# A decoder's second cross attention: heads on strips of 32 rows, four heads at a time, with a new order of scores, turns and values

## The chip, the cores and the metric

The kernel runs as one program on the 8 cores of one Trainium2 chip. A core has a matrix engine (TensorE, in the rows PE, its weight loads PEld), a vector engine (VectorE, DVE), a scalar engine (ScalarE, ACT), GpSimd (POOL) and an engine that issues DMAs (SyncE, SP). They run at the same time, each through its own instructions in order, and wait for one another on semaphores. TensorE writes into PSUM, 8 banks of 128 rows by 512 float32 columns; the others read it. The metric is the device time of the slowest core in microseconds (us).

## What is computed

A decoder of two layers over x of shape (4, 256, 128); core c takes 128 of the 1024 tokens for what is done per token. Layer 0 is self attention, cross attention and a mixture of 8 experts; layer 1 is a differential self attention, the second cross attention (x1), and again experts. The part that is changed is x1, with 16 heads of 8 columns:

```
q = x @ Wq.T
k = concatenate([x_text @ Wk.T, x @ Wk.T], axis=1)
v = concatenate([x_text @ Wv.T, x @ Wv.T], axis=1)
scores = einsum('bhnd,bhkd->bhnk', q, k) / sqrt(d)
first = tanh(gate) * ones_like(scores[..., :1])
rest = softmax(scores[..., 1:], axis=-1)
out = einsum('bhnk,bhkd->bhnd', concatenate([first, rest], axis=-1), v)
out = layernorm(out.astype(bfloat16)) * ln_g + ln_b
out = out @ Wp.T + bp
```

The context has 64 tokens, of which the first takes the gate, so a softmax runs over 63 + 256 = 319 keys (`X1K`). A core has 128 queries.

## The kernel before

The program is written by hand: `order()` (L182) yields the steps of the whole kernel in one list, and each engine's block runs through that list and emits its own part of each step (`scores`, `exps`, `turn`, `values` and so on). So the list sets the order on every engine at once. `Banks` (L248) gives each product a PSUM bank from a named ring of banks and makes TensorE wait until the bank's last reader is done: `SCORES` are banks 0 to 2, `TURNS` 3 and 4, `OUTS` 5, `REST` 6 and 7. MATMULs in float32 stand in the trace as two records per product ("x2" is one product).

The x1 stage goes head by head. The normalized tokens are turned (L521) and copied behind the context's columns into `XC` (L867). `x1_query` and `x1_keys` are one full-size product each; the queries of all heads are negated and scaled by VectorE into `q_neg` (L1395), and the keys copied by ScalarE into `x1_keys`. For each head `mask_` (L1148) makes a copy of the queries in which the rows of the other heads are zero, `QB[:, s, 0:P]`. Then, a round for each head (`attention`, L80):

- `scores`: one product of 128 rows by 319 columns into a bank of `SCORES` (L508).
- `exps`: VectorE takes the least of each row. It does so with `tensor_tensor_reduce` (L1165), which also writes the sum of the scores and a constant into `x1_spare`, that nobody reads; a second instruction reads out the minimum. ScalarE exponentiates from PSUM into `PR` (L893), with that minimum as bias.
- `turn`: two heads behind, three transposes of 128 columns into a bank of `TURNS` (L566), copied to `PT` by VectorE for even heads (L1186) and by ScalarE for odd ones (L867).
- `values`: when four heads are turned, 12 products of 32 output rows, four heads side by side, accumulate in bank 5 (L508, `PS<-PT,x_vals`), and ScalarE copies the sums to `x1_or`. The unused columns of `x1_vals` are ones, which gives the softmax's divisor.

`x1_back` turns the sums back (L817), `x1_heads` divides (L1408, L1409) and adds the first key's part, and `x1_out` goes on to the output product, behind which the last normalization and the experts (f1) follow. The names that the trace prints leave out numbers: `x_keys` is `x1_keys`, `PS<-of_second` products with the identity, some of which only keep TensorE busy (`stay_busy`, `d1_fill`).

The differential self attention (d1) ahead of it already works on strips: four heads, each on 32 of the 128 rows, and a product takes 32 rows of both operands (`d1_up`, `d1_down`: L508 `PS<-QB,d_qs` and `PS<-QB,d_k`). Its projections `d1_project` make such a layout with products into 16 output rows, and `d1_masks_` (L1127) forms the columns that mask and scale rows.

## Time and profile before

| | us |
|---|---|
| three runs | 198.46, 198.27, 198.01; median 198.27 |
| the profiled execution | 198.22 |
| its slowest core, first to last instruction | 196.4 |
| its quickest core | 193.4 |
| x1, from the query product to the start of the last values | 147.72 to 171.23 |

Over the span of 196.4 us TensorE is busy 87%, VectorE 61%, ScalarE 43% and GpSimd 23%; the DMAs are over by 60 us. How to read a row of a timeline: start, duration from the first to the end of the last of the merged instructions, engine, line of the kernel, operation, what is written and read with its shape, count, and in brackets how long the engine sat idle before it and for whom. A window's row has its bounds and length, then busy time and count of PE, PEld, DVE, ACT and POOL, the granted clock of TensorE as a share of 2.4 GHz, the DMA share and GB/s. A queued instruction can start before the one ahead of it has ended.

### The profile page before, as it was taken

Reading aid. Unit: us, or ns where it says so; the run is one execution under the profiler, and the core shown is the slowest. Engines: PE = TensorE matmul, PEld = TensorE weight load, DVE = VectorE, ACT = ScalarE, POOL = GpSimd, SP = SyncE. Lnnn points to the kernel's source line nnn. Section 1 sums busy time; section 2 is a strip of 40 time slices with the busy share of each in tenths; the row PEclk is TensorE's granted clock in tenths of the full one; section 3 lists DMA queues with packets and bytes.
Section 4 is the critical chain, followed back from the end, with each engine's and each line's share of the span. In section 5 each row is a group of like instructions: output and inputs, shape, how many; then the busy total and the mean of one; then the engine's idle time right before and its main releaser. Section 6 shows DMA issues by size and latency. Waiting matters only on the chain.

```text
span 196.4 us, 4350 instructions; the slowest of 8 cores (193.4 to 196.4 us)
## 1 busy us (share of the span) xinstructions
PE 171.0 (87%) x1596; PEld 128.2 (65%) x1596; DVE 119.2 (61%) x408; ACT 84.7 (43%) x207; POOL 45.0 (23%) x67
## 2 busy tenths in 40 slices
PE   7839997986899989898999999999789899678991
PEld 7628875865469988797755433334776566567991
DVE  0483799881767467565398768612266865443743
ACT  2164567875144941240402574567003655415220
POOL 8167097100200101288580000000031000010001
PEclk9996999999999999999999999999999999999998
DMA  4900746006940000000000000000000000000000
GB/s 138 258 7 3 258 172 224 2 3 220 324 194 3 2 0 0 3 3 0 2 3 0 0 5 0 0 3 2 0 0 0 3 0 2 3 0 3 0 0 13
DMA packets 1284, 9.11 MB, mean 46 GB/s; under 512 B 240, under 2 KB 496, under 8 KB 752
## 3 DMA queue, kind: packets, MB, share of 16 engines
q1 hardware_dynamic: 1264, 8.84, 13.5%
q8 instruction: 13, 0.21, 0.5%
q14 instruction: 7, 0.06, 0.1%
HBM read 8.77 MB, written 0.07 MB: 45 GB/s over the span
## 4 chain that ended last, share of the span: by engine, by line
PE 49%; DVE 15%; issue 15%; ACT 7%; POOL 7%; DMA 5%; SPq 0%; POOLq 0%; DVEq 0%; ACTq 0%
PE PS L508 40%; DMA of_third<-in_third 5%; PE PS L570 3%; POOL QB L1043 2%; PE PS L566 2%; ACT PR L883 2%; POOL QB L1048 2%; DVE PR L1157 1%; DVE QB L1296 1%; ACT PT L867 1%; DVE acc L1347 1%; PE PS L740 1%; PE PS L762 1%; PE PS L521 1%; DVE x_mx L1299 1%
## 5 line engine op out<-in xcount | busy, mean ns | idle before, releaser
L508 PE MATMUL PS<-of_second 128*128 128x128 f32 x202 | 26.9, 279 | 2.2 <-DVEq L1215 1.1
L508 PEld LDWEIGHTS PS<-of_second 128*128 128x128 f32 x202 | 24.3, 192 | 6.0 <-issue 2.4
L1054 POOL TENSOR_TENSOR rstd<-ve,neghalf 128x1 f32<-128x1 f32 x9 | 5.0, 555 | 82.5 <-DVE ve L1238 82.5
L1194 DVE TENSOR_REDUCE d_top<-PS 128x2 f32<-128x512 f32 x32 | 20.1, 685 | 5.5 <-PE PS L508 5.1
L508 PE MATMUL PS<-k_all,QB 128*128 128x256 f32 x64 | 17.7, 411 | 3.9 <-POOL QB L1034 3.1
L883 ACT ACTIVATE PR<-PR,least 128x256 f32<-128x256 f32 x32 | 16.0, 501 | 9.7 <-DVE least L1157 9.5
L508 PE MATMUL PS<-QB,d_k 32*128 32x512 f32 x64 | 19.2, 631 | 0.3 <-DVE d_top L1194 0.3
L508 PE MATMUL PS<-QB,d_qs 32*128 32x512 f32 x64 | 19.3, 630 | 0.0
L508 PEld LDWEIGHTS PS<-k_all,QB 128*128 128x128 f32 x64 | 11.9, 203 | 6.2 <-POOL QB L1034 3.5
L946 ACT ACTIVATE PR<-PS 128x512 f32<-128x512 f32 x16 | 9.1, 597 | 14.8 <-PE PS L508 14.6
L867 ACT COPY PT<-PS 128x512 f32<-128x512 f32 (+1 forms) x24 | 13.0, 540 | 4.8 <-PE PS L570 3.2
L1175 DVE TENSOR_SCALAR PR<-PR,recip 128x256 f32<-128x256 f32 x32 | 13.3, 455 | 0.6
L1157 DVE CUSTOM_DVE_ANT_0 PR<-PS,bias_neg 128x256 f32<-128x256 f32 x32 | 12.0, 417 | 1.3 <-PE PS L508 1.2
L570 PE MATMUL PS<-of_second,PR 128*128 128x128 f32 x64 | 10.2, 285 | 2.2 <-issue 1.2
L1034 POOL TENSOR_SCALAR QB<-q_neg,of_first 128x256 f32<-128x256 f32 x13 | 11.9, 933 | 0.0
L508 PE MATMUL PS<-x_keys,QB 128*128 128x319 f32 x32 | 11.4, 449 | 0.3 <-DVE QB L1148 0.3
L1058 POOL TENSOR_TENSOR rstd<-ve,neghalf 128x2 f32<-128x2 f32 x2 | 1.4, 710 | 42.5 <-DVE ve L1254 42.5
L893 ACT ACTIVATE PR<-PS,least 128x319 f32<-128x319 f32 x16 | 8.5, 532 | 6.0 <-DVE least L1165 5.9
L570 PEld LDWEIGHTS PS<-of_second,PR 128*128 128x128 f32 x64 | 7.8, 147 | 4.9 <-issue 4.0
L946 ACT ACTIVATE PT<-PS 128x512 f32<-128x512 f32 x16 | 8.7, 616 | 4.8 <-PE PS L508 4.8
L508 PEld LDWEIGHTS PS<-QB,d_qs 32*128 32x128 f32 x64 | 6.5, 183 | 5.8 <-issue 5.0
L1043 POOL TENSOR_SCALAR QB<-d_k,d_only 128x128 f32<-128x128 f32 x14 | 8.2, 608 | 5.4 <-DVEq L1371 5.4
(209 smaller groups left out, 325.9 us busy)
## 6 DMA issues: line engine op xcount, KB each, us to landing
of_sixth<-in_sixth SPq DMA_DIRECT2D x1, 3456.0 KB, 14.3
of_fourth<-in_fourth SPq DMA_DIRECT2D x1, 2056.0 KB, 9.9
of_fifth<-in_fifth SPq DMA_DIRECT2D x1, 1057.0 KB, 4.8
of_third<-in_third SPq DMA_DIRECT2D x1, 1025.0 KB, 9.7
of_first<-in_first SPq DMA_DIRECT2D x1, 586.0 KB, 5.1
of_second<-in_second SPq DMA_DIRECT2D x1, 320.0 KB, 6.5
d_w<-in_fifth SPq DMA_DIRECT2D x16, 4.0 KB
out<-X SPq DMA_DIRECT2D x1, 64.0 KB, 1.6
```

Source lines behind the costliest of these rows:

```text
L508: return pe.matmul(o, l, r, start=start, stop=stop, skip_group_check=True)
L570: last = pe.transpose(PS[:, i, kt * T + qt * P:kt * T + (qt + 1) * P], probs(kind, s, qt)[:, kt * P:(kt + 1) * P], ident)
L867: act.copy(dst, src(i)).then_inc(banks.free[i], 1)
L883: last = act.activation(probs(kind, s, qt), probs(kind, s, qt), ACT.Exp, scale=-1.0, bias=least[:, s, qt, 0:1], accum_out=sums[:, s, qt, 0:1])
L893: act.activation(PR[:, s % RING, 0:X1K], PS[:, i, 0:X1K], ACT.Exp, scale=-1.0, bias=least[:, s, 0, 0:1]).then_inc(banks.free[i], 1)
L946: act.activation(d1_probs(g, kt, i), PS[:, k, :], ACT.Exp).then_inc(banks.free[k], 1)
L1034: pool.tensor_scalar(QB[:, s, :], q_neg[:, 0, :], mask[:, m:m + 1], None, ALU.mult).then_inc(masked_p, 1)
L1043: last = pool.tensor_scalar(d1_km[:, g, j, q * P:(q + 1) * P], d1_k[:, g, q * P:(q + 1) * P], d1_only[:, j:j + 1], None, ALU.mult)
L1054: pool.tensor_tensor(rstd[:, q:q + 1], ve[:, q:q + 1], neghalf[:, :], ALU.pow).then_inc(rstd_new, 1)
L1157: last = dve.tensor_tensor_reduce(out=probs(kind, s, qt), in0=PS[:, i, qt * T:(qt + 1) * T], in1=bias_neg[:, qt, :], scale=1.0, scalar=HIG ...
L1175: last = dve.tensor_scalar(probs(kind, s, qt), probs(kind, s, qt), recip[:, s, qt, 0:1], None, ALU.mult)
L1194: dve.tensor_reduce(d1_top[:, g % 2, qt, :, at:at + 1].rearrange("p j w -> p (j w)"), PS[:, k, :].rearrange("p (j t) -> p j t", j=2), AX.X ...
```

## The change

`x1_rounds` takes the place of `attention` for x1. Queries and keys are laid out like those of the self attention: head 4g + i has its 8 rows at the start of strip i of group g, in `x1_q` and `x1_k`, which now lie in parts of `QB`. The products that make them have 32 output rows each and take the columns from the head's first on (`wide` lets the slice run on), and `x1_rows`, formed once among the head masks, zeroes the rows that belong to other heads and carries the scale. The 16 mask copies and `x1_spare` are gone. A score product takes 32 rows; the four of a group go to banks 0, 1, 2 and 7 (`X1_SCORES`), one after another. Behind them stand the four turns of the group before, and between the second and the third of these the values of the group before that. The minimum is a plain `tensor_reduce`. `x1_valued`, three copies, moves from VectorE to ScalarE. Both `x1_back` use bank 6. In the self attention the projections' weights become 32 columns wide.

```diff
+def x1_rounds():
+    steps = [("x1_keys", 0), ("x1_keys", 1)]
+    for g in range(G4 + 1):
+        if g < G4:
+            steps += [("x1_pair", 2 * g), ("x1_pair", 2 * g + 1)] + [("exps", "x1", G4 * g + n) for n in range(G4)]
+        if g == 0:
+            steps += [("x1_keys", 2), ("x1_keys", 3), ("x1_values",), ("x1_valued",)]
+        if g > 0:
+            steps += [("turn", "x1", G4 * (g - 1) + n) for n in range(G4)]
+        if g > 1:
+            steps.insert(len(steps) - 2, ("values", "x1", g - 2))
+    return steps + [("x1_back", 0), ("values", "x1", G4 - 1)]
...
-    yield ("x1_keys",)
-    yield ("x1_values",)
-    yield from first_masks("x1")
-    rounds = attention("x1", H, FIRST_MASKS)
-    rounds[2].insert(0, ("x1_valued",))
-    for r in rounds:
-        yield from r[:-1] if r[-1] == ("values", "x1", G4 - 1) else r
-    yield ("x1_back", 0)
-    yield ("values", "x1", G4 - 1)
+    yield from x1_rounds()
...
-X1_VALUES = (5, 6, 7)
+X1_VALUES, X1_SCORES, X1_KEYS = (5, 6), (0, 1, 2, 7), (3, 4, 5, 6)
...
-        V = {}
+        V, wide = {}, {}
         for p, parts in PACKS.items():
             at = 0
             for name, w in parts:
                 V[name] = packs[p][:, at:at + w]
+                wide[name] = packs[p][:, at:min(at + w + STRIP, PACK_COLS[p])]
...
-        x1_keys = sb("x1_keys", [P, X1K])
+        x1_k = QB[:, H:H + 5, :].rearrange("p a t -> p (a t)")[:, 0:G4 * X1K].rearrange("p (g t) -> p g t", t=X1K)
+        x1_q = QB[:, H + 6:H + 8, :].rearrange("p a (b t) -> p (a b) t", t=P)
+        x1_rows = sb("x1_rows", [P, 2])
...
                 if s == 0:
-                    banks.await_read(pe, {"a0": "a0_k", "x1": "x1_k"}[kind])
+                    banks.await_read(pe, "a0_k")
                 if masked_by_pool(kind, s):
                     pe.wait_ge(masked_p, MASKED_P[(kind, s)])
                 else:
                     pe.wait_ge(masked, MASKED[(kind, s)])
                 i = banks.take(pe, ("a", kind, s), SCORES)
-                if kind == "a0":
-                    for tt in range(QT):
-                        last = mm(PS[:, i, tt * T:(tt + 1) * T], QB[:, s, tt * P:(tt + 1) * P], k_all[:, 0, :])
-                else:
-                    last = mm(PS[:, i, 0:X1K], QB[:, s, 0:P], x1_keys[:, :])
+                for tt in range(QT):
+                    last = mm(PS[:, i, tt * T:(tt + 1) * T], QB[:, s, tt * P:(tt + 1) * P], k_all[:, 0, :])
...
-                for key, w in (("d1_k", V["d1_wk"]), ("d1_q", V["d1_wq"])):
+                for key, w in (("d1_k", wide["d1_wk"]), ("d1_q", wide["d1_wq"])):
                     k = banks.take(pe, (key, q), TURNS)
                     for g in range(G4):
                         for i in range(G4):
-                            h = G4 * g + i
-                            last = mm(PS[STRIP * i:STRIP * i + 2 * HD, k, g * P:(g + 1) * P],
-                                      w[:, 2 * HD * h:2 * HD * (h + 1)], d1_xT[:, q, :])
+                            o = 2 * HD * (G4 * g + i)
+                            last = mm(PS[STRIP * i:STRIP * (i + 1), k, g * P:(g + 1) * P], w[:, o:o + STRIP],
+                                      d1_xT[:, q, :])
...
-                i = banks.take(pe, "x1_q", REST)
-                mm(PS[:, i, 0:P], V["x1_wq"], XC[:, TC - 1:TC - 1 + P]).then_inc(banks.full[i], 1)
-            def x1_keys_():
+                k = banks.take(pe, "x1_q", REST)
+                for g in range(G4):
+                    for i in range(G4):
+                        o = HD * (G4 * g + i)
+                        last = mm(PS[STRIP * i:STRIP * (i + 1), k, g * P:(g + 1) * P], wide["x1_wq"][:, o:o + STRIP],
+                                  XC[:, TC - 1:TC - 1 + P])
+                last.then_inc(banks.full[k], 1)
+            def x1_keys(g):
                 banks.await_read(pe, ("x1_x", 1))
-                i = banks.take(pe, "x1_k", TURNS)
-                mm(PS[:, i, 0:X1K], V["x1_wk"], XC[:, 0:X1K]).then_inc(banks.full[i], 1)
+                k = banks.take(pe, ("x1_k", g), X1_KEYS)
+                for i in range(G4):
+                    o = HD * (G4 * g + i)
+                    last = mm(PS[STRIP * i:STRIP * (i + 1), k, 0:X1K], wide["x1_wk"][:, o:o + STRIP], XC[:, 0:X1K])
+                last.then_inc(banks.full[k], 1)
+            def x1_pair(n):
+                g = n // 2
+                if n == 0:
+                    pe.wait_ge(x1_ready, 1)
+                if n % 2 == 0:
+                    banks.await_read(pe, ("x1_k", g))
+                for s in (2 * n, 2 * n + 1):
+                    k = banks.take(pe, ("a", "x1", s), X1_SCORES)
+                    rows = slice(STRIP * (s % G4), STRIP * (s % G4 + 1))
+                    mm(PS[:, k, 0:X1K], x1_q[rows, g, :], x1_k[rows, g, :]).then_inc(banks.full[k], 1)
...
             def x1_back(n):
-                i = banks.take(pe, ("x1_o", n), REST)
+                i = banks.take(pe, ("x1_o", n), REST[:1])
...
+            def x1_keys(g):
+                i = banks.await_full(act, ("x1_k", g))
+                act.activation(x1_k[:, g, :], PS[:, i, 0:X1K], ACT.Copy, scale=x1_rows[:, 0:1]).then_inc(banks.free[i], 1)
+            def x1_valued():
+                for kb in range(X1B):
+                    copy_out(("x1_v", kb), x1_vals[:, kb, :, 0:HD],
+                             lambda i: PS[:, i, 0:D].rearrange("p (h d) -> p h d", d=HD))
...
+                dve.tensor_copy(x1_rows[:, 0:1], d1_only[:, 0:1])
+                link(dve.tensor_scalar(x1_rows[:, 1:2], d1_only[:, 0:1], -SCALE, None, ALU.mult))
...
                 if not masked_by_pool(kind, s):
-                    w, m = (T, a0_row(s)) if kind == "a0" else (P, s)
-                    last = dve.tensor_scalar(QB[:, s, 0:w], q_neg[:, 0, 0:w], mask[:, m:m + 1], None, ALU.mult)
+                    m = a0_row(s)
+                    last = dve.tensor_scalar(QB[:, s, :], q_neg[:, 0, :], mask[:, m:m + 1], None, ALU.mult)
...
                 else:
                     i = banks.await_full(dve, ("a", kind, s))
-                    if s >= 2:
-                        dve.wait_ge(least_new, s - 1)
-                    dve.tensor_tensor_reduce(out=x1_spare[:, s % 2, :], in0=PS[:, i, 0:X1K],
-                                             in1=shift[:, :].to_broadcast([P, X1K]), scale=1.0, scalar=HIGHEST,
-                                             op0=ALU.add, op1=ALU.min,
-                                             accum_out=least[:, s, 0, 0:1]).then_inc(least_new, 1)
+                    dve.tensor_reduce(least[:, s, 0, 0:1], PS[:, i, 0:X1K], AX.X, ALU.min).then_inc(least_new, 1)
...
                 i = banks.await_full(dve, "x1_q")
-                link(dve.tensor_scalar(q_neg[:, 0, 0:P], PS[:, i, 0:P], -SCALE, None, ALU.mult))
+                link(dve.tensor_scalar(x1_q[:, :, :], PS[:, i, :].rearrange("p (g t) -> p g t", t=P), x1_rows[:, 1:2],
+                                       None, ALU.mult))
                 dve.sem_inc(banks.free[i], 1)
-            def x1_valued():
-                dve.wait_ge(zeroed, 3)
-                for kb in range(X1B):
-                    i = banks.await_full(dve, ("x1_v", kb))
-                    dve.tensor_copy(x1_vals[:, kb, :, 0:HD], heads(PS[:, i, 0:D])).then_inc(banks.free[i], 1)
+                dve.sem_inc(x1_ready, 1)
```

TensorE at the start of the stage, before (L508 `XC,of_fifth` makes queries and keys, `of_fifth,XC` the values' operand, `x_keys,QB` is a head's score product, L566 its three transposes):

```order
L508 MATMUL PS<-XC,of_fifth 128x128
L508 MATMUL PS<-XC,of_fifth 128x319
L508 MATMUL PS<-of_fifth,XC 128x128 x3
L508 MATMUL PS<-x_keys,QB 128x319 x4
L566 MATMUL PS<-of_second,PR 128x128 x3
L508 MATMUL PS<-x_keys,QB 128x319
L566 MATMUL PS<-of_second,PR 128x128 x3
```

And after, from the query product to the second values (L518 for all products, `QB 128x319` are four score products, `PT,x_vals` the values of four heads, L573 the turns):

```order
L518 MATMUL PS<-XC,of_fifth 32x128 x16
L518 MATMUL PS<-XC,of_fifth 32x319 x8
L518 MATMUL PS<-QB 128x319 x4
L518 MATMUL PS<-XC,of_fifth 32x319 x8
L518 MATMUL PS<-of_fifth,XC 128x128 x3
L518 MATMUL PS<-QB 128x319 x4
L573 MATMUL PS<-of_second,PR 128x128 x12
L518 MATMUL PS<-QB 128x319 x4
L573 MATMUL PS<-of_second,PR 128x128 x6
L518 MATMUL PS<-PT,x_vals 32x128 x12
L573 MATMUL PS<-of_second,PR 128x128 x6
```

Scores and turns alternated head by head; now four scores stand in a row, half the key products and the products for the values' operand come between the first and the second four, and the first values stand between two pairs of turns.

VectorE at the start of the stage, before (L1148 a mask, L1165 the minimum in two instructions, L1402 the copies of the values' operand, L1186 a turned head):

```order
L1395 TENSOR_SCALAR q_neg<-PS 128x128
L1148 TENSOR_SCALAR QB<-q_neg,of_first 128x128 x4
L1165 ISA x_spare,least<-PS,shift 128x319
L1165 ISA least 128x1
L1402 COPY x_vals<-PS 128x16x8 x3
L1148 TENSOR_SCALAR QB<-q_neg,of_first 128x128
```

And after (L1427 the queries, L1200 the minima, L1218 turned heads):

```order
L1427 TENSOR_SCALAR QB<-PS,x_rows 128x512
L1200 TENSOR_REDUCE least<-PS 128x1 x8
L1218 COPY PT<-PS 128x384 x2
L1200 TENSOR_REDUCE least<-PS 128x1 x4
L1218 COPY PT<-PS 128x384 x2
L1200 TENSOR_REDUCE least<-PS 128x1 x4
L1218 COPY PT<-PS 128x384 x4
```

The masks and the three copies are gone, and the copies of turned heads stand behind four minima, where they stood behind one or two.

## Rows read from the trace of the kernel before

**Rows 1.** The page's head and the clock granted to TensorE, by fortieths.

```profile
span 196.4 us, 4350 instructions; the slowest of 8 cores (193.4 to 196.4 us)
...
PEclk9996999999999999999999999999999999999998
```

**Rows 2.** Timeline, start of the x1 attention: start us, us, engine, line, operation, tiles, count.

```profile
147.72 1.03 PE L508 MATMUL PS<-XC,of_fifth 128*128 128x128 f32 x4
...
149.27 1.88 PE L508 MATMUL PS<-x_keys,QB 128*128 128x319 f32 x6
...
150.11 0.49 DVE L1165 CUSTOM_DVE_ANT_0 x_spare<-PS,shift 128x319 bf16<-128x319 f32 x1 [0.51 <-PE PS L508]
...
150.73 0.53 ACT L893 ACTIVATE PR<-PS,least 128x319 f32<-128x319 f32 x1 [1.51 <-DVE least L1165]
```

**Rows 3.** Timeline, TensorE, from the first to the last product with the values.

```profile
157.08 0.86 PE L508 MATMUL PS<-PT,x_vals 128*32 128x128 f32 x24 [0.65 <-DVE PT L1186]
...
157.87 0.80 PE L508 MATMUL PS<-x_keys,QB 128*128 128x319 f32 x2
...
158.51 0.49 PE L566 MATMUL PS<-of_second,PR 128*128 128x128 f32 x3
...
158.84 0.70 PE L508 MATMUL PS<-x_keys,QB 128*128 128x319 f32 x2
...
167.66 0.86 PE L508 MATMUL PS<-PT,x_vals 128*32 128x128 f32 x24 [0.71 <-DVE PT L1186]
...
171.23 0.86 PE L508 MATMUL PS<-PT,x_vals 128*32 128x128 f32 x24 [0.60 <-ACT PT L867]
```

**Rows 4.** Timeline, VectorE and ScalarE inside one group of heads.

```profile
160.58 0.48 DVE L1165 CUSTOM_DVE_ANT_0 x_spare<-PS,shift 128x319 bf16<-128x319 f32 x1
...
161.18 0.48 DVE L1165 CUSTOM_DVE_ANT_0 x_spare<-PS,shift 128x319 bf16<-128x319 f32 x1
...
161.60 0.47 ACT L867 COPY PT<-PS 128x384 f32<-128x384 f32 x1
161.71 0.56 DVE L1186 COPY PT<-PS 128x384 f32<-128x384 f32 x1
161.96 0.54 ACT L893 ACTIVATE PR<-PS,least 128x319 f32<-128x319 f32 x1
...
170.40 0.48 ACT L867 COPY PT<-PS 128x384 f32<-128x384 f32 x1 [0.75 <-PE PS L566]
```

**Rows 5.** Timeline, self attention: four products by strips, what follows on TensorE and VectorE.

```profile
97.02 1.14 PE L508 MATMUL PS<-QB,d_qs 32*128 32x512 f32 x8
...
98.09 0.94 PE L508 MATMUL PS<-of_second 128*128 128x128 f32 x6
98.17 5.47 DVE L1194 TENSOR_REDUCE d_top<-PS 128x2 f32<-128x512 f32 x9 [1.58 <-PE PS L508]
```

**Rows 6.** Timeline, self attention: products into 32 or 16 output rows, and their readers.

```profile
93.61 1.94 PE L508 MATMUL PS<-d_xT,of_fifth 128*16 128x128 f32 x64 [0.40 <-issue]
...
94.84 0.81 DVE L1369 TENSOR_SCALAR d_k<-PS,d_rows 128x512 f32<-128x512 f32 x1 [2.01 <-PE PS L508]
...
114.57 1.06 PE L508 MATMUL PS<-PR,d_vals 128*32 128x512 f32 x8
...
115.70 0.58 ACT L867 COPY d_oT<-PS 128x512 f32<-128x512 f32 x1 [0.43 <-PE PS L508]
```

**Rows 7.** Windows: us, busy by engine (count), granted clock; core 2, then core 6.

```profile
170.00:175.00 5.00, 3.40 (x43) 2.57 (x42) 1.95 (x9) 1.31 (x4) 0.36 (x1) 1.00 0.01 3
...
102.00:104.00 2.00, 1.72 (x6) 0.80 (x7) 1.85 (x4) 0.00 (x0) 0.00 (x0) 1.00 0.00 0
104.00:106.00 2.00, 2.00 (x12) 1.46 (x10) 1.66 (x4) 0.60 (x1) 0.00 (x0) 0.52 0.00 0
106.00:108.00 2.00, 2.00 (x13) 1.76 (x11) 1.14 (x3) 1.36 (x3) 0.00 (x0) 0.63 0.00 0
```

**Rows 8.** Timeline, VectorE, the first operation after the head masks and routing are formed.

```profile
70.40 0.29 DVE L1383 TENSOR_TENSOR x_v<-PS,x_rs 128x128 f32<-128x128 f32 x1 [0.95 <-ACT x_rs L962]
```

More of the change, by code:

```diff
@@ L413, in decoder @@
         shift = sb("shift", [P, 1])
-        x1_spare = sb("x1_spare", [P, 2, X1K], BF16)
         spare = sb("spare", [P, 1])
@@ L424, in decoder @@
         padded = sem("padded")
+        x1_ready = sem("x1_ready")
         gate_exp = sem("gate_exp")
@@ L855, in _ @@
                     "d1_values": d1_values, "d1_back": d1_back, "d1_on_turn": d1_on_turn, "x1_context": x1_context, "x1_turn": x1_turn,
-                    "x1_query": x1_query, "x1_keys": x1_keys_, "x1_values": x1_values, "x1_weights": x1_weights, "x1_back": x1_back,
+                    "x1_query": x1_query, "x1_keys": x1_keys, "x1_pair": x1_pair, "x1_values": x1_values, "x1_weights": x1_weights, "x1_back": x1_back,
                     "x1_out": x1_out, "f1_turn": f1_turn, "f1_logits": f1_logits, "f1_up": f1_up, "f1_down": f1_down}
@@ L987, in _ @@
                     "x1_turn": lambda q: tile_out(("x1_x", q), XC[:, TC - 1 + q * P:TC - 1 + (q + 1) * P]),
-                    "x1_keys": lambda: copy_out("x1_k", x1_keys[:, :], lambda i: PS[:, i, 0:X1K]),
+                    "x1_keys": x1_keys, "x1_valued": x1_valued,
                     "x1_out": x1_out,
@@ L1455, in _ @@
                     "d1_heads": d1_heads, "x1_context": x1_context,
-                    "x1_query": x1_query, "x1_valued": x1_valued, "x1_heads": x1_heads, "f1_logits": f1_logits,
+                    "x1_query": x1_query, "x1_heads": x1_heads, "f1_logits": f1_logits,
                     "f1_choose": f1_choose, "f1_gates": f1_gates, "x1_weights": x1_weights, "f1_hidden": f1_hidden,
```

## The prediction

> **What bounds the kernel now.** I read the page's head first: the slowest core spans 196.4 us and the quickest 193.4, and TensorE's clock is at its upper level (2.4 GHz) but for one slice near 15 us and the last [rows 1]. The profiled execution took 198.22 us, 1.8 more than its span, and 0.05 under the median 198.27 of three; I sum against 198.22. The change touches one stage, the second cross attention (x1), so next the timeline there. It starts at 147.72 with the query product [rows 2] and is over when the last product with the values starts at 171.23 [rows 3]; everything behind that is unchanged and follows it rigidly, being one chain of normalization and the last experts. So the stage's length of 23.5 us is what can shrink.
>
> Inside it, products with the values start at 157.08 and 167.66, two groups of four heads apart, so a group takes 5.29 us [rows 3]. TensorE needs for one head a score product (158.84 back to 157.87, less the turn, 0.64 after a change of tile and some 0.54 otherwise) and three turns of 0.33 (158.51 to 158.84), say 0.87, four times 3.5; the values take 0.79 (157.08 to 157.87). That is 4.3 of 5.29, and the remaining 1 us is waiting, 0.65 to 0.71 of it ahead of the values for a copy of the turned tile just made [rows 3]. TensorE's own work is the bound, with a wait in every group.
>
> **The change, part by part.** *Scores.* Four heads now stand on four strips of 32 rows. The self attention already does this: four products of 512 columns start at 97.02, the first full-size matmul after them at 98.09 and the reading VectorE at 98.17, 1.07 and 1.15 later [rows 5]. A single full-size product of 319 columns is read 0.84 after its start (149.27 to 150.11) [rows 2]. The difference, 0.31 for 193 columns, is what the columns of one product cost, so the four run side by side, and four of 319 columns are ready at 0.84 and let TensorE go on at 1.07 - 0.32 = 0.75. Against four times 0.54 that takes 1.4 us of TensorE per group, 5.6 in all.
>
> *Query and keys.* One product of each becomes 16 narrow ones. In the self attention 32 MATMULs of this shape (half of the 64 that start at 93.61) occupy 1.94/2 = 0.97 and are read at 94.84, 1.23 later; the copy of 512 columns takes 0.81 [rows 6]. So the query starts at 147.72, is read at 148.95 and stands at 149.76. Four key products into 32 rows each: the nearest row has 512 columns and is read 1.13 after its start (114.57 to 115.70) [rows 6], so 1.13 - 0.32 = 0.81 here. The first keys start at 148.69, are read at 149.50 and copied by ScalarE in under 0.5 (the 384-column copy takes 0.47, [rows 4]): scores can start at **150.0**, where they start at 149.27 now: 0.7 us lost.
>
> *Minima and masks.* The mask products of VectorE go (custom minimum to custom minimum is 0.60 with one mask between, 160.58 to 161.18 [rows 4]; the mask is a third of it). The plain minimum reads 319 columns; nine 512-column reductions take 5.47, 0.61 each [rows 5]. In proportion that is 0.38; the custom form, which lasts 0.48 [rows 4], is the other end. I take 0.40, near the proportional one, since the operations overlap. So the change from custom to plain brings nothing by itself.
>
> *Round 0.* Counted from 150.0: minima start at 0.84, 1.24, 1.64, 2.04; each exponential 0.54 behind its minimum's start (the custom form needs 0.62, 150.11 to 150.73 [rows 2]), the fourth at 2.58. ScalarE's next operation follows 0.36 later (161.60 to 161.96 [rows 4]). Behind the exponentials stand the copies of key groups 2 and 3, at 2.94 and 3.30. The first product with the context's values needs the bank that the first of these frees: 2.94 + 0.43 + 0.10 = 3.47. It is copied by ScalarE at 3.92, and the third of them needs that bank again: 4.3. The scores of group 1 are queued behind it on TensorE: 150.0 + 4.6 = **154.6**. Here is the added wait, with TensorE idle for some 1.5 us.
>
> *Rounds 1 to 3.* From the scores' start: minima end at 2.52, VectorE copies the first turned tile at 2.44 to 3.00 (0.56 [rows 4]), ScalarE the second at 2.94 to 3.42. TensorE meanwhile has scores to 0.75, two turns to 1.41, and an older group's values (0.80) to 2.3. Then it waits: there are two banks for turned tiles, and the third turn needs the first copy, behind all four minima. It starts at 3.10 and the fourth at 3.00 + 0.42 + 0.10 = 3.52. With the turn's 0.33 and 0.12 for the return to strips (an estimate, between nothing and the 0.22 below; so is the 0.10 after a copy, between nothing and the 0.35 of the last values) the next scores start at **3.97**. So a group costs 3.97 and not 5.29; the values no longer wait for their copies, but the turns do. Round 4 begins at 154.6 + 3 x 3.97 = 166.5.
>
> *Round 4 and end.* Its first turns wait for the last round's copies: 166.8 and 167.15; values 167.6 to 168.35; two turns from 168.35 and 168.7; the last copy runs 169.2 to 169.7. Today the last values start 0.35 after that copy ends (170.88 to 171.23 [rows 3, 4]), so **170.05** against 171.23: 1.2 us gained. The turning back of groups 0 to 2 lies between and is done by 169.5. The end of the stage is as now: 198.22 - 1.2 = **197.0 us**.
>
> *The rest.* The self attention's weights become 32 columns wide instead of 16. The narrow ones pass at 1.94/64 = 0.030 us each [rows 6] and the values' 32-wide ones at 0.86/24 = 0.036 with the tail of the last [rows 3]: 0, at most 0.2 for each of two projections. Two tiny VectorE operations follow the head masks; VectorE waits 0.95 for ScalarE there at 70.40 [rows 8], which hides them; without that cover they would cost 0.4.
>
> *A rule that speaks against it.* Of the 1.07 between 97.02 and 98.09 four products leave 1.07 - 0.85 = 0.22 (512 columns four times at 2.4 GHz are 0.85) for leaving the strips [rows 5], and today a group changes tile sizes twice, then four times. The Trainium skill's TensorEngine Tiling (Array Packing), Key Properties, says a change of tiling mode drains TensorE. My sum has 0.12 for the return on the path; with 0.22 there, as the row has it for the other direction, it would be 197.4.
>
> **Rivals.** *The clock falls.* The clock has a price here: core 6 was granted 0.52 and 0.63 in 104 to 108, after 1.72 of 2.00 us busy with strips and waits [rows 7]; that is (0.48 + 0.37) x 2 x 2 = 3.4 us at 1.2 GHz. Rounds 0 and 1 have strips, narrow products and two waits of 1.5 us. Against it: at 170 to 175 the engine is busy 3.40 of 5.00 and keeps 1.00 [rows 7], and a fall costs only if it strikes the core that ends last. Price: at half speed a round's TensorE work (0.75 + 1.32 + 0.80) becomes 5.4 us with its changes of tile, 1.4 over 3.97, so one such stretch gives 198.4, **no change**. Held at the lower level for two such stretches it is 2.8: **199.8, slower**; it decides from 1.2 / (1.4/3.4) = 2.9 us at 1.2 GHz on the last core. The Trainium skill's TensorE: Matmul & The Clock Gate (Part 4) says that transposes don't count as busy for the clock as products do, and half of TensorE's time in these rounds is transposes. No run here takes the two apart.
> *The strips don't run side by side.* Then the change doesn't do what it says: the fourth product is ready 3 x 0.54 later, of which the minima's pace hides 1.2; about 0.5 in each of four groups, 199.0. Against it stands the row at 97.02, with all banks free as here.
> *Hand-offs at the dear end.* I took 0.10 after a copy; the last values pay 0.35 [rows 3, 4]. With 0.35 at every wait of a turn the round is 4.2 to 4.3, round 0 5.1: 198.2, no change.
>
> **How the numbers follow.** Forecast 0.64, with a range of its own from 195.7 (minima at 0.38, no change-of-tile cost, hand-offs at 0.05, so 0.3 off each of four rounds) to 197.8 (minima at 0.45). One fall 0.12, longer low clock 0.09, no overlap 0.05, dear hand-offs 0.10. A measurement tells 0.2% (0.4 us) from no change: faster 0.64, same 0.12 + 0.10 = 0.22, slower 0.14. The range takes in the forecast's bounds, one fall and the dear hand-offs, 195.5 to 198.8; the other two lie above.
>
> **What would show it.** In the changed profile: scores start near 150.0 and 154.6, then every 3.97; four x 319-column products read at 0.84; the third turn of a group waits for VectorE's copy, not for an exponential; no values wait; minima every 0.40; the clock 1.00 from 150 to 172 on the last core; the last values at 170.05. It is wrong if a round takes more than 4.3, if the clock falls, or if the turns' copies come ahead of the minima, when TensorE's 3.1 us of work per round would set the pace and the time be below 195.

## The result, and the profile after

The changed kernel takes **200.38 us** (median of five runs) against 198.27 for the one before beside it. One of the five, 208.73, fell into a slower state in which the cores of one die show a lower clock, and no ratio in this document takes in such runs; the other four took 199.39 to 200.68. The ratio is 1.0096, with a 95% interval from 1.0059 to 1.0132. It is slower by 1%. The forecast of 197.0 has the wrong sign, and the range, which ended at 198.8, doesn't hold the result.

The page's head of the profiled execution (200.68 us), which answers to [rows 1]:

```profile
span 197.9 us, 4420 instructions; the slowest of 8 cores (193.9 to 197.9 us)
...
PEclk9996999999999999999998799999999999999998
```

The slowest core shows no low clock from slice 30 on, where x1 lies. But each core has a page of its own. The view of the cores (span, mean granted clock of TensorE), four of its lines:

```profile
core 1: 197.0 us, clock 0.979
...
core 5: 197.5 us, clock 0.978
core 6: 196.5 us, clock 0.974
core 7: 197.9 us, clock 0.979
```

Before, no core had less than 0.985. To see what belongs to x1, I measure the stage on every core, from the start of the query product to the start of the last values (first and last row of the two fences below): before it is 23.51 or 23.52 us on all eight. After it is 23.63 to 23.65 on cores 2, 3 and 7, and 24.07, 24.37, 24.66, 24.44 and 25.90 on cores 0, 1, 4, 5 and 6. So two things are to be explained: why the stage is no shorter on a core at full clock, and what the other five cores lose.

**A core at full clock.** Timeline of core 7, start of the stage (answers to [rows 2, 6]; columns as there):

```profile
149.07 2.16 PE L518 MATMUL PS<-XC,of_fifth 128*32 128x128 f32 x48
150.29 0.75 DVE L1427 TENSOR_SCALAR QB<-PS,x_rows 128x512 f32<-128x512 f32 x1 [1.79 <-PE PS L518]
...
151.38 0.82 PE L518 MATMUL PS<-QB 32*128 32x319 f32 x8
...
152.18 1.68 DVE L1200 TENSOR_REDUCE least<-PS 128x1 f32<-128x319 f32 x4 [1.15 <-PE PS L518]
152.79 1.78 ACT L919 ACTIVATE PR<-PS,least 128x319 f32<-128x319 f32 x4 [0.97 <-DVE least L1200]
154.44 0.96 ACT L985 ACTIVATE QB<-PS,x_rows 128x319 f32<-128x319 f32 x2
155.04 1.33 PE L518 MATMUL PS<-of_fifth,XC 128*128 128x128 f32 x6 [1.63 <-ACT QB L985]
...
156.30 0.82 PE L518 MATMUL PS<-QB 32*128 32x319 f32 x8
```

The first scores start 2.31 after the query product (2.28 forecast), four products are read after 0.80, and four minima take 1.68. Then TensorE stands still for 1.63 us until ScalarE, behind four exponentials, has copied the third group of keys. The scores of group 1 start 4.92 after the first.

The next round and the end of the stage, core 7 (answers to [rows 3, 4]):

```profile
160.46 0.82 PE L518 MATMUL PS<-QB 32*128 32x319 f32 x8
...
161.30 1.68 DVE L1200 TENSOR_REDUCE least<-PS 128x1 f32<-128x319 f32 x4 [0.76 <-PE PS L518]
161.91 1.78 ACT L919 ACTIVATE PR<-PS,least 128x319 f32<-128x319 f32 x4 [0.86 <-DVE least L1200]
162.02 0.86 PE L518 MATMUL PS<-PT,x_vals 128*32 128x128 f32 x24
162.90 0.54 DVE L1218 COPY PT<-PS 128x384 f32<-128x384 f32 x1
163.55 0.50 ACT L893 COPY PT<-PS 128x384 f32<-128x384 f32 x1
163.59 1.13 PE L573 MATMUL PS<-of_second,PR 128*128 128x128 f32 x6 [0.71 <-DVE PT L1218]
...
164.64 0.82 PE L518 MATMUL PS<-QB 32*128 32x319 f32 x8
...
172.71 0.86 PE L518 MATMUL PS<-PT,x_vals 128*32 128x128 f32 x24 [0.65 <-ACT PT L893]
```

The chain is the one forecast: the third turn waits for VectorE's copy behind four minima (0.71 us idle), the fourth for ScalarE's behind four exponentials, the values for nothing. A round is 4.18 (160.46 to 164.64), 1.1 less than a group before. All of it is given back: at the start (0.8 more to the first scores, a first round of 4.92) and at the end (8.07 from the last scores to the last values).

**A core whose clock falls.** Windows of core 6 (columns as in [rows 7]; the clock is the third figure from the end), then TensorE's timeline there:

```profile
150.00:152.00 2.00, 0.58 (x3) 0.47 (x4) 0.23 (x1) 1.84 (x6) 0.00 (x0) 1.00 0.00 0
152.00:154.00 2.00, 2.00 (x12) 0.94 (x12) 0.00 (x0) 0.74 (x3) 0.00 (x0) 0.68 0.00 0
154.00:156.00 2.00, 1.60 (x10) 1.14 (x6) 1.86 (x5) 1.27 (x4) 0.00 (x0) 0.50 0.00 0
...
160.00:162.00 2.00, 2.00 (x28) 1.38 (x26) 1.48 (x4) 2.00 (x5) 0.00 (x0) 0.50 0.00 0
162.00:164.00 2.00, 2.00 (x21) 1.31 (x14) 0.56 (x1) 0.84 (x3) 0.00 (x0) 0.76 0.04 8
```

```profile
151.42 1.33 PE L518 MATMUL PS<-of_fifth,XC 128*128 128x128 f32 x6 [1.64 <-ACT QB L985]
152.68 1.45 PE L518 MATMUL PS<-QB 32*128 32x319 f32 x8
...
157.87 1.45 PE L518 MATMUL PS<-QB 32*128 32x319 f32 x8
```

The clock falls to its lower level (1.2 GHz) right behind the wait of round 0 (busy 0.58 of 2.00) and stays there through two rounds. The four score products take 1.45 and not 0.82, and the round 5.19 (152.68 to 157.87) and not 4.16. Cores 0, 1, 4 and 5 have shorter falls between 154 and 162.

### The profile page after: what moved, and what is told of

It reads as the page before. It is cut to its first block, busy times and chain, and to the rows that moved or that the text cites. A ratio compares the mean times of both kernels' runs of the same rounds, so it can differ in the third digit from the quotient of the medians.

```text
span 197.9 us, 4420 instructions; the slowest of 8 cores (193.9 to 197.9 us)
## 1 busy us (share of the span) xinstructions
PE 170.8 (86%) x1656; PEld 126.6 (64%) x1656; DVE 115.4 (58%) x375; ACT 86.6 (44%) x213; POOL 45.0 (23%) x67
## 4 chain that ended last, share of the span: by engine, by line
PE 47%; DVE 16%; issue 15%; ACT 8%; POOL 7%; DMA 5%; SPq 0%; POOLq 0%; DVEq 0%; ACTq 0%
PE PS L518 38%; DMA of_third<-in_third 5%; PE PS L577 3%; DVE least L1200 3%; POOL QB L1078 2%; PE PS L573 2%; ACT PR L909 2%; POOL QB L1083 2%; DVE PR L1194 1%; DVE QB L1328 1%; DVE acc L1379 1%; PE PS L747 1%; PE PS L769 1%; PE PS L531 1%; ACT PT L893 1%
## 5 line engine op out<-in xcount | busy, mean ns | idle before, releaser
L518 PE MATMUL PS<-of_second 128*128 128x128 f32 x202 | 26.9, 279 | 2.2 <-DVEq L1247 1.1
L518 PEld LDWEIGHTS PS<-of_second 128*128 128x128 f32 x202 | 24.3, 192 | 6.0 <-issue 2.4
L518 PE MATMUL PS<-QB,d_qs 32*128 32x512 f32 x64 | 20.8, 671 | 0.0
L518 PE MATMUL PS<-QB,d_k 32*128 32x512 f32 x64 | 20.4, 678 | 0.3 <-DVE d_top L1226 0.3
L518 PE MATMUL PS<-k_all,QB 128*128 128x256 f32 x64 | 17.3, 403 | 3.3 <-POOL QB L1069 2.5
L518 PEld LDWEIGHTS PS<-k_all,QB 128*128 128x128 f32 x64 | 11.6, 198 | 5.6 <-POOL QB L1069 2.9
L1207 DVE TENSOR_SCALAR PR<-PR,recip 128x256 f32<-128x256 f32 x32 | 12.8, 442 | 0.6
L577 PE MATMUL PS<-of_second,PR 128*128 128x128 f32 x64 | 10.3, 286 | 2.2 <-issue 1.2
L518 PEld LDWEIGHTS PS<-QB,d_qs 32*128 32x128 f32 x64 | 7.1, 191 | 5.5 <-issue 4.6
L573 PE MATMUL PS<-of_second,PR 128*128 128x128 f32 x48 | 7.6, 282 | 3.4 <-DVE PT L1218 3.1
L1200 DVE TENSOR_REDUCE least<-PS 128x1 f32<-128x319 f32 x16 | 6.7, 482 | 6.0 <-PE PS L518 6.0
L518 PEld LDWEIGHTS PS<-QB,d_k 32*128 32x128 f32 x64 | 7.2, 194 | 4.1 <-DVE QB L1233 2.3
```

Of the source, the lines that this page charges most:

```text
L518: return pe.matmul(o, l, r, start=start, stop=stop, skip_group_check=True)
L573: last = pe.transpose(PS[:, i, kb * P:(kb + 1) * P], PR[:, s % RING, kb * P:(kb + 1) * P], ident)
L577: last = pe.transpose(PS[:, i, kt * T + qt * P:kt * T + (qt + 1) * P], probs(kind, s, qt)[:, kt * P:(kt + 1) * P], ident)
L1200: dve.tensor_reduce(least[:, s, 0, 0:1], PS[:, i, 0:X1K], AX.X, ALU.min).then_inc(least_new, 1)
L1207: last = dve.tensor_scalar(probs(kind, s, qt), probs(kind, s, qt), recip[:, s, qt, 0:1], None, ALU.mult)
```

## The experiments

"Ratio" is that of the kernel's runs to the runs of the kernel before beside them, with its 95% interval; "stage" is measured as above, in one profiled execution. Their numbers give the order in time; here they stand by subject: the clock, what sets the rounds, round 0, then the parts one by one.

### TensorE kept busy in its waits

```diff
-            steps += [("x1_keys", 2), ("x1_keys", 3), ("x1_values",), ("x1_valued",)]
+            steps += [("x1_keys", 2), ("x1_keys", 3), ("d1_fill", 6, 3), ("x1_values",), ("x1_valued",)]
...
+        if 0 < g < G4:
+            steps.insert(len(steps) - 2, ("d1_fill", 7 if g == 1 else 3, 6))
```

`d1_fill` multiplies with the identity into a bank that nobody reads.

> The changed kernel with 22 products with the identity put into TensorE's waits of the x1 stage (6 after the keys of groups 2 and 3, 7 in round 1, 3 each in rounds 2 and 3); each takes about 0.23 us and all fit into the waits seen. If the lower clock in the stage is what makes the changed kernel slower, no core falls to 1.2 GHz between its query product and its last values, the stage is 23.6 to 23.8 us on all eight cores (with the change: 23.63 to 23.65 on three, 24.1 to 25.9 on five), and the time drops from 200.0 to 198.3 to 198.8. If the clock is not the cause, the time stays at 199.4 to 200.7.

Measured: 198.48 us, ratio 0.9994 [0.9968, 1.002]; stage 23.57 to 23.60 on all eight cores. Windows of core 6 around round 0, where the waits are now filled:

```profile
151.00:153.00 2.00, 2.00 (x24) 1.23 (x17) 1.55 (x4) 1.51 (x4) 0.00 (x0) 1.00 0.00 0
153.00:155.00 2.00, 1.90 (x13) 1.34 (x11) 0.00 (x0) 1.63 (x5) 0.00 (x0) 1.00 0.00 0
```

The expectation counts 22 products; the edit has 6 + 7 + 3 + 3 = 19, and the trace shows them. These 19 products, whose results nobody reads, take the whole 1% away, while e3 (below), run beside it without them, stays at 1.0102. So the loss against before is the clock, and the new order, with the clock held, gains nothing.

### ScalarE's and VectorE's copies between the exponentials and minima

```diff
-            steps += [...] + [("exps", "x1", G4 * g + n) for n in range(G4)]
+        steps += ex[:2] + tu[:2] + ex[2:]
...
-            steps.insert(len(steps) - 2, ("values", "x1", g - 2))
+            steps.append(("values", "x1", g - 2))
+        steps += tu[2:]
```

`ex` are a group's four minima and exponentials, `tu` the four turns and copies of the group before.

> The changed kernel with one thing moved: VectorE and ScalarE copy the first two turned heads behind the first two minima and exponentials of a group, not behind all four. If the copies behind four minima are what holds the third and fourth turn, these start 0.5 to 0.8 us earlier, a round shrinks from 4.17 to 3.4 to 3.7 us, the stage from 23.6 to 21.7 to 22.3, and the time falls to 197 to 198.5, less wherever the clock falls. If the round is bound elsewhere (by ScalarE or by the banks of the scores), it stays at 4.0 to 4.2.

Measured: 197.31 us, ratio 0.9913 [0.9877, 0.9949]; stage 21.41 to 21.43 on five cores, 22.07 to 22.42 on three with falls. Core 5:

```profile
152.46 0.82 PE L520 MATMUL PS<-QB 32*128 32x319 f32 x8
...
154.10 0.55 DVE L1220 COPY PT<-PS 128x384 f32<-128x384 f32 x1
...
155.79 1.15 PE L520 MATMUL PS<-QB 32*128 32x319 f32 x8
...
159.27 1.05 PE L520 MATMUL PS<-QB 32*128 32x319 f32 x8
```

VectorE's first copy starts 1.64 after the scores and not 2.44, and the rounds are 3.33 and 3.48, somewhat less than expected: the place of the copies was what set 4.18. With the products of e1 put into the two waits that are left (6 and 3 of them):

> The copies between the minima (as in the run e4_copies_between) and 9 products with the identity in TensorE's waits: 6 behind the keys of groups 2 and 3, 3 in round 1. Without them five cores had a stage of 21.4 us and three, whose clock fell, 22.1 to 22.4. If the clock explains those three, all eight are at 21.4 to 21.5 and the median drops from 197.3 to about 196.5; if it does not matter for the last core, 197.3 stays.

Measured: 196.17 us, ratio 0.9886 [0.9839, 0.9933], stage 21.41 to 21.44 on all eight, clock 1.00. The median is lower by 1.1 us than without the fills, though the two intervals overlap.

### A third bank for turned tiles, the order left as it is

```diff
+X1_TURNS = (3, 4, 6)
...
-                i = banks.take(pe, ("t", kind, s), TURNS)
+                i = banks.take(pe, ("t", kind, s), TURNS if kind == "a0" else X1_TURNS)
```

> The changed kernel with a third bank (6) for turned tiles in x1, its order of steps as it is. If the rounds of 4.18 us are held by the bank that the third turn needs, the third turn now goes straight behind the values, and only the fourth has to wait, for VectorE's first copy, which ends 3.06 us after the scores' start: the fourth turn at 3.2 and the next scores at 3.65 in place of 4.18, three times 0.5 less, and some 0.3 less in the last round; the wait of round 0 (4.92) stays. Stage 21.8 us where the clock does not fall, 198.5 us in all. The rival, that the late ScalarE copies or the turns' own hand-offs set the round whatever the bank: rounds of 4.1 to 4.2, stage 23.5, about 200.4 us.

Measured: 196.85 us, ratio 0.9943 [0.9915, 0.997]; stage 21.55 to 21.57 on cores 5, 6 and 7, 22.09 to 22.47 on the five whose clock falls. Core 5:

```profile
158.09 0.82 PE L519 MATMUL PS<-QB 32*128 32x319 f32 x8
...
160.44 0.55 PE L574 MATMUL PS<-of_second,PR 128*128 128x128 f32 x3
161.22 0.52 PE L574 MATMUL PS<-of_second,PR 128*128 128x128 f32 x3 [0.23 <-DVE PT L1219]
161.66 0.82 PE L519 MATMUL PS<-QB 32*128 32x319 f32 x8
```

The third turn no longer waits, the fourth waits 0.23, and the round is 3.57. The copies are where they were, so what they held up in the third turn was the bank. The rounds came out as expected (3.65), the time 1.6 us below; round 0 kept its wait, and the clock still falls on five cores behind it.

### The scores of group 1 ahead of the values' operand

```diff
-            steps += [("x1_keys", 2), ("x1_keys", 3), ("x1_values",), ("x1_valued",)]
+            steps += [("x1_keys", 2), ("x1_keys", 3)]
...
+        if g == 1:
+            steps[len(steps) - 2:len(steps) - 2] = [("x1_values",), ("x1_valued",)]
```

The operand's three products now share one bank and one copy.

> The changed kernel with one thing moved: the product for the values' operand (one bank and one copy instead of three) stands behind the scores and the first two turns of group 1, and the copies keep their places behind four minima and four exponentials. If the 4.92 us of round 0 come from the scores being queued behind that operand, the scores of group 1 start 2.1 us after the first ones (their last product waits for the last exponential, at 3.3), the scores of group 2 at about 6.9 where they stand at 9.1 now, and rounds 2 and 3 stay at 4.18: stage 21.4 to 21.7 us, 198.0 us or a little less. If round 0 was set by the key copies and exponentials of ScalarE instead, what is gained in round 0 is lost again in round 1: stage 23.3 or more, about 200 us.

Measured: 196.09 us, ratio 0.9906 [0.9889, 0.9924], 1.9 us below what was expected; stage 21.15 to 21.19 on all eight cores, and the clock 1.00 in it on every one. Core 0:

```profile
148.43 0.82 PE L520 MATMUL PS<-QB 32*128 32x319 f32 x8
...
150.51 1.96 PE L520 MATMUL PS<-QB 32*128 32x319 f32 x8
...
155.09 0.82 PE L520 MATMUL PS<-QB 32*128 32x319 f32 x8
...
158.21 1.13 PE L575 MATMUL PS<-of_second,PR 128*128 128x128 f32 x6 [0.71 <-DVE PT L1220]
...
159.27 0.82 PE L520 MATMUL PS<-QB 32*128 32x319 f32 x8
```

The scores of group 1 start at 2.08, those of group 2 at 6.66 where they stood at 9.08; the rounds behind are 4.18 with the same wait of 0.71. The clock stays up on all cores though the waits of 0.71 are still there. What is gone are the two long ones: 1.63 us in round 0, and 1.50 ahead of the third turn of round 1 (core 7 of the changed kernel, at 159.43), where the operand now stands. The falls come with them: with the first left as it is and the second cut to 0.71 (e4), three cores still fell. No run filled only one of the two, and how much of the 2.5 us comes from the single bank and copy of the operand, and not from its place, was not tried.

### Both, and all three

e6 has the copies between the minima (as e4) and the operand behind the scores of group 1 (as e10); e11 has the third bank besides.

> As e4_copies_between, but the products for the values' operand, now in one bank with one copy, stand behind the scores and the first two turns of group 1. If round 0 is long because the scores of group 1 are queued behind them and they behind ScalarE's copies, round 0 shrinks from 4.93 to 3.3 to 3.5 us, the stage from 21.4 to 19.8 to 20.2, and the time goes to 195.5 to 196.5. If the exponentials of group 0 set round 0, it stays over 4.5.

Measured: 194.64 us, ratio 0.9804 [0.9761, 0.9848]; stage 19.42 to 19.45 on all eight, clock 1.00 in it. Both the stage and the time are below what was expected.

> The order of e6_scores_first with the third bank for turned tiles. In e6 the turns of rounds 1 to 3 wait for no bank; the one wait of a turn for a copied tile is 0.49 us in the last round. So the stage should be 18.9 to 19.1 us in place of 19.4, with rounds as in e6, and the time 194.1 to 194.4 us. If the last round is set by the minima and exponentials instead: 19.4 and 194.6 us, no change.

Measured: **193.86 us**, ratio 0.9803 [0.9785, 0.9822], stage 19.18 to 19.22: 0.24 less than in e6, as the wait of 0.49 in the last round shrinks to 0.16; the two times can't be told apart. Of the kernels here this one has the lowest median. Core 1:

```profile
153.83 1.30 PE L523 MATMUL PS<-QB 32*128 32x319 f32 x8
...
157.46 1.05 PE L523 MATMUL PS<-QB 32*128 32x319 f32 x8
```

A round is 3.63, no shorter than in e9 (3.57) or e4 (3.33 and 3.48), though no turn waits in it. Four scores take 1.30 and 1.05 there, where they take 0.82 in the changed kernel. What sets this round was not tried.

### The values of a group right behind its own turns

```diff
-        if g > 1:
-            steps.insert(len(steps) - 2, ("values", "x1", g - 2))
+            if g < G4:
+                steps.append(("values", "x1", g - 1))
```

> The changed kernel with the values of a group right behind its own fourth turn, not a group later. They then wait for the copy of that turn, 1.1 us behind its start, so a round grows from 4.17 to 5.4 to 5.7 us, the last round is shorter by one product block, the stage is 26 to 27.5 us, and the time 201.5 to 204. If waits there were hidden, the stage stays under 24.5.

Measured: 207.23 us, ratio 1.0427 [1.0383, 1.0471]. Core 2 keeps its clock in two rounds:

```profile
152.28 0.82 PE L518 MATMUL PS<-QB 32*128 32x319 f32 x8
...
155.40 1.11 PE L573 MATMUL PS<-of_second,PR 128*128 128x128 f32 x6 [1.50 <-DVE PT L1218]
157.38 0.86 PE L518 MATMUL PS<-PT,x_vals 128*32 128x128 f32 x24 [0.87 <-ACT PT L893]
158.17 0.82 PE L518 MATMUL PS<-QB 32*128 32x319 f32 x8
```

A round is 5.89 and not 5.4 to 5.7: values a group later are worth 1.7 us a round at full clock. With 2.4 us of waits in each round, core 2's stage is 29.4 us, and every other core has a longer one, up to 33.1; with that the time is 3 us above what was expected, 204 at most.

### The strips in the old order, head by head

```diff
+    rounds = [[s for s in r if s[0] != "mask"] for r in attention("x1", H, FIRST_MASKS)]
+    rounds = [[("x1_pair", s[2]) if s[0] == "scores" else s for s in r] for r in rounds if r]
```

> Only the layout of the change: queries and keys on strips, no masks, plain minima, but scores, turns and values in the old order, head by head. A lone product by strips saves nothing on TensorE (0.54 us for 319 columns, and 0.1 to 0.2 more at each change of tile), so if the gain in TensorE's work comes from four products in a row, a group takes 5.6 to 6.4 us and not 5.3, the stage over 25 us, the time over 200. If the masks on VectorE were what held the old order, the stage is at or under 23.5.

Measured: 216.68 us, ratio 1.0912 [1.0865, 1.0958]. Seven cores are at 0.50 from 160 to 180; core 6 is at 1.00 throughout its x1 and shows the order's own cost:

```profile
153.17 0.80 PE L513 MATMUL PS<-QB 32*128 32x319 f32 x2
153.90 0.55 PE L568 MATMUL PS<-of_second,PR 128*128 128x128 f32 x3
154.38 0.80 PE L513 MATMUL PS<-QB 32*128 32x319 f32 x2
...
158.00 0.86 PE L513 MATMUL PS<-PT,x_vals 128*32 128x128 f32 x24
...
163.63 0.86 PE L513 MATMUL PS<-PT,x_vals 128*32 128x128 f32 x24
```

A lone strip product and three turns take 1.21 (153.17 to 154.38), where a full-size one and three turns took 0.97 (157.87 to 158.84, [rows 3]). So here strips pay only when four stand together; alone they make the group 5.63 us (158.00 to 163.63), the stage on core 6 is 26.91, and the clock does the rest. Windows of core 0, whose stage is 40.31:

```profile
150.00:160.00 10.00, 8.65 (x45) 3.98 (x36) 3.64 (x8) 5.20 (x13) 0.00 (x0) 0.76 0.00 0
160.00:170.00 10.00, 10.00 (x45) 4.99 (x44) 2.89 (x6) 2.87 (x7) 0.00 (x0) 0.50 0.01 2
```

Here waits are not what holds the clock down. TensorE has one long wait, 1.20 us ahead of the first turn; behind it, it is busy 10.00 of 10.00 us, with lone score products, turns and values, and stays at 1.2 GHz. Core 6 does the same work and stays at 2.4 GHz. Which part of the work matters, the turns for one, no run tells.

### The two parts without an order

The self attention's 32-wide weights, put into the kernel before:

```diff
-                for key, w in (("d1_k", V["d1_wk"]), ("d1_q", V["d1_wq"])):
+                for key, w in (("d1_k", wide["d1_wk"]), ("d1_q", wide["d1_wq"])):
```

> The kernel before with only the weights of the self attention's projections made 32 columns wide instead of 16. Three of eight cores had a lower clock around 100 to 110 us in the changed kernel's profile, one in that of before. If the wider projections cost something or cause these falls, the time rises by 0.5 to 1.5 us over 198.2. If they are free, as I predicted, it stays within 0.3 us of before and the projections of a tile take 1.94 us.

Measured: 198.33 us, ratio 0.9989 [0.9962, 1.0016]: nothing.

The custom minimum put back into the changed kernel:

```diff
-                    dve.tensor_reduce(least[:, s, 0, 0:1], PS[:, i, 0:X1K], AX.X, ALU.min).then_inc(least_new, 1)
+                    dve.tensor_tensor_reduce(out=x1_spare[:, s % 2, :], in0=PS[:, i, 0:X1K],
...
```

> The changed kernel with the custom minimum of before in place of the plain one. If minima of both kinds follow each other every 0.40 us, rounds 1 to 3 stay at 4.16 to 4.18 us and the stage at 23.6 to 23.8 where the clock holds. If the plain form is the quicker in this place, a round grows by 0.1 to 0.3 us. Either way the time is that of the changed kernel, 199.4 to 200.7, or above.

Measured: 200.87 us, ratio 1.0102 [1.0069, 1.0135], beside 1.0096 of the changed kernel: no difference. The stage is 23.62 on the two cores that keep their clock; it is longer on the other six.

## Why the prediction was wrong

**What held.** The strips run side by side (four products in 0.82, read at 0.80). Minima come every 0.40. The first scores stand at 2.31, not 2.28. The order of the chain is right in every round: TensorE's own work is no longer the bound, the third turn waits for VectorE's copy and that copy for four minima. The wide weights and the plain minimum cost and bring nothing (e2, e3).

**The sum of the stage** was the first step that failed. Forecast 22.33 us long (147.72 to 170.05), it is 23.64 on core 7: 0.03 to the first scores, then

- Round 0, forecast 4.6, measured 4.92: +0.32. The first key copy starts 3.06 after the scores and not 2.94, and each copy and hand-off to TensorE behind it, to the operand's first product (0.60 from the copy's start where 0.53 was summed) and back, took a little more.
- Rounds 1 and 2, forecast 3.97, measured 4.16 and 4.18: +0.40 together. "Each exponential 0.54 behind its minimum's start" was the wrong figure. [Rows 2] have 0.62; I took the plain minimum as quicker, and it is 0.61 (161.30 to 161.91). The copy behind the four starts 1.64 after the first exponential, where I had 1.56, and lasts 0.50, not 0.48. So the fourth turn starts about 0.2 later, and the next scores with it.
- From the last scores to the last values, forecast 7.52 (a round of 3.97 and 3.55), measured 8.07: +0.55. The same 0.2 once more, then the second turn of the last group (0.15), its last copy (0.12) and the values behind that copy (0.06).

Together 1.30: the chain of waits was right, but errors of 0.1 to 0.2 that come back from round to round add up to more than the 1.2 us that it was to gain. The rival "hand-offs at the dear end" (198.2, at 0.10) gave about the round and the time that e1 shows (4.16 to 4.19, 198.48), but for another reason: it put 0.35 behind every copy, and the third turn starts 0.15 after VectorE's copy ends (163.44 to 163.59), near the 0.10 of the sum. Its figure came out by luck.

**The clock** was the second step that failed; the sum put it at nothing, and it alone made the kernel slower than before (e1). By the ratios (1.0096, and 0.9994 with the waits filled) it costs 1.0%, 2.0 us; with the 1.3 of the stage that is about the distance from 197.0 to the result. I had seen the two waits of 1.5 us, and held against them a stretch with 3.40 us busy of 5.00 at full clock [rows 7]. That stretch has many short waits. [Rows 7] also had the nearer case, strips and waits at 102 to 104 and then 0.52 and 0.63, but I gave the two clock rivals 0.21 in all, on the ground that a fall would have to strike the core that ends last. Five of eight cores fell. The forecast's price of one stretch was also summed wrongly: its terms, doubled, are 5.74 and not 5.4; core 6 shows 5.19 and 5.45 for its two slow rounds. The price in the stage was smaller than forecast, since a slower TensorE first uses up its waits: core 0 spends 3.4 us at 1.2 GHz (0.51 in 158 to 160, 0.63 in 160 to 162) and loses 0.43, not 1.4; core 6 spends 10.2 (four windows of 2 us at 0.50, one at 0.68, one at 0.76) and loses 2.26. But the time is that of the slowest of eight, and the cores also differ by what happened earlier: core 5 was at 0.83 from 10 to 20 us, reached x1 late and then lost 0.8 more. Over four runs the mean core is at 195.9 us against 195.1 before, and the slowest at 197.3 to 198.6 against a median of 196.4. With five cores falling, it is likely that one of them is late already; this is argued from these means and not tried. I priced the fall for one core, and should have asked on how many it comes.

Not explained is the profiled run itself in one point: its slowest core, 7, had full clock in x1 and was late from the start (query product at 149.07 against 147.72), after falls at 10 to 20 us and in the self attention. The latter (100 to 110 us) are at 0.83, 0.83 and 0.88 on cores 0, 2 and 7 here and at 0.83 on core 6 before; in e2 they were on four cores, with no difference in the time. Whether they come more often with this change was not tried.

**Leaving and entering strips.** The third and fourth turn start at 163.59 and last 1.13, of which the last three transposes are 0.52 to 0.55 (e9's rows). So the fourth starts at 164.17 to 164.20 and the next scores 0.44 to 0.47 later, 0.11 to 0.14 over the turn's 0.33: the return to strips costs the 0.12 of the sum, not the 0.22 of the other direction. The Trainium skill's TensorEngine Tiling (Array Packing), Key Properties, says that the change of mode drains the engine; the trace agrees, and the amount is small beside a round of 4.18.

## What to carry to other kernels

When work of TensorE is replaced by waits of the same length, nothing is gained and the clock can fall: after a change of order, look at the stage on each core, not on the slowest alone, and test with idle products whether the clock is what was lost. When copies stand behind a whole group of other work, find which resource they hold: here one more PSUM bank, or two copies moved ahead of two minima and two exponentials, each took 2 us out of the stage. And a small operand that only later work needs should not stand ahead of work that is ready now: moved behind it, and made with one bank and one copy, it gave 2.5 us and the steady clock besides.

## What was not expected of the hardware

- In the profiled executions the falls in x1 go with the long waits and not with shorter ones: five of eight cores fell with waits of 1.63 and 1.50 us, five with 1.64 and 1.17 (e9), three with 1.64 and 0.71 (e4), all eight with 1.64 and then 1.50 and 0.87 in each round (e8), none with 0.71 at most (e10), and none with 0.83 at most (before). Each count is from one execution.
- Waits are not the whole of it: in e7 seven cores fell behind a single long wait of 1.20 us and stayed at 0.50 from 160 to 180 with TensorE busy all the time, while the eighth stayed at 1.00 with the same work.
- The low clock costs less than its share where the engine waits anyway: 0.13 to 0.23 us for each us at 1.2 GHz in this stage, on the five cores. In e7, where it doesn't wait, core 0 spent 30.7 us there and lost 13.4 against core 6, 0.44 for each.
- A plain `tensor_reduce` and the custom minimum feed the exponential equally late (0.61 and 0.62 us), though the custom one is a different instruction with a second one to read out.
- A lone product of 32 rows by 319 columns is no cheaper than one of 128 rows: with its three turns and the changes of tile it takes 0.24 us more (1.21 against 0.97).
